# The four pieces of w1 laid out by expert, loaded in another order, and four experts' low parts added by GpSimd earlier

## The edit

w1's pieces become one tensor `w1p` with the four pieces of an expert side by side. The last pair of experts (6, 7) is loaded first, pairs 0 and 1 after the patch projection, pair 2 after the second group of value projections. ScalarE makes the high parts in the order HIGHS. GpSimd adds the low parts of the 64-row pieces of experts 6, 7, 0 and 1 only, ahead of the other low parts; those of experts 2 to 5 go by accumulating DMAs (six in all instead of four). The bias rows of b1 are split in eight rows that lie in the space of the transposed rows, which now wait until they have been copied. Some counts of `idle_work` change.

```diff
 PAIRS = E // 2
-BR = 96
+BR = E
+AH, AL, BH, BL = range(4)
+HIGHS = ((6, AL), (7, AL), (6, BL), (7, BL), (0, AL), (1, AL), (0, BL), (1, BL),
+         (2, AL), (3, AL), (2, BL), (3, BL), (4, BL), (5, BL), (4, AL), (5, AL))
+THIN_POOL = (6, 7, 0, 1)
+LOW_DMAS = 6
 EPS = 1e-5
...
                                   for n in ("qah", "qal", "qbb", "qbl"))
+        with ExitStack() as lent:
             gah, gal, gbb, gbl = (lent.enter_context(nc.sbuf_tensor(n, [P, VGE], F32R))
-        w1ah = sb("w1ah", [P, E, F], F32R)
-        w1al = sb("w1al", [P, E, F])
-        w1bh = sb("w1bh", [P, E, F], F32R)
-        w1bl = sb("w1bl", [P, E, F])
-        b1r = sb("b1r", [BR, E * F // BR])
-        b1h = sb("b1h", [BR, E * F // BR], F32R)
-        b1l = sb("b1l", [BR, E * F // BR], F32R)
+        w1p = sb("w1p", [P, E, 4, F])
+        w1r = w1p.bitcast(F32R)
         starts = [sum(sizes[:i]) for i in range(len(sizes) + 1)]
...
         hnTb = sb("hnTb", [HI + 1, TOKENS])
+        b1r = hnTa[0:BR, 0:F]
+        b1h = hnTb[0:BR, 0:F].bitcast(F32R)
+        b1l = hnTa[32:32 + BR, 0:F].bitcast(F32R)
         wqa = spot[5]
...
             sp.dma_start(scales[E:E + 3, :], bk.partition_broadcast(3)).then_inc(S["s_bk"], 16)
-            sp.dma_start(b1r[:, :], bias1).then_inc(S["d_b1"], 16)
-            def thin_weights(g):
+            sp.dma_start(b1r, bias1).then_inc(S["d_b1"], 16)
+            def first_weights(g):
+                pair = slice(2 * g, 2 * g + 2)
+                sp.dma_start(w1p[:, pair, AL, :], w1[pair, 0:LO, :].rearrange("e p f -> p e f")).then_inc(d_wa[g], 16)
                 for i in range(2):
-                    sp.dma_start(w1bl[i * HI:(i + 1) * HI, 2 * g:2 * g + 2, :],
-                                 w1[2 * g:2 * g + 2, LO:D, :].rearrange("e p f -> p e f")).then_inc(d_wb[g], 16)
-            for g in range(1, PAIRS):
-                thin_weights(g)
+                    sp.dma_start(w1p[i * HI:(i + 1) * HI, pair, BL, :],
+                                 w1[pair, LO:D, :].rearrange("e p f -> p e f")).then_inc(d_wb[g], 16)
+            first_weights(3)
             sp.wait_ge(S["t_sum"], 1)
-            for g in range(PAIRS):
-                sp.dma_start(w1al[:, 2 * g:2 * g + 2, :],
-                             w1[2 * g:2 * g + 2, 0:LO, :].rearrange("e p f -> p e f")).then_inc(d_wa[g], 16)
+            first_weights(0)
+            first_weights(1)
             sp.wait_ge(S["pe_vg"], 2)
-            thin_weights(0)
+            first_weights(2)
...
             pool.wait_ge(S["p_clear"], 2)
-            pool.memset(gbl[HI:P, :].bitcast(F32), 0.0).then_inc(S["p_clear"], 1)
-            pool.wait_ge(S["p_clear"], 3)
-            for i, g in enumerate((gah, gal, gbb, gbl)):
-                pool.memset(g[:, VG:VGE].bitcast(F32), 0.0).then_inc(S["p_clear"], 1)
-                pool.wait_ge(S["p_clear"], 4 + i)
             def low_parts(src_a, src_b, ah, al, bb, bl, high, done):
...
-            def low_of_pair(rows, minus_high, made):
-                pool.wait_ge(S["a_hi"], made)
-                pool.dma_start(rows, minus_high.bitcast(F32), accum_op=ALU.add).then_inc(S["d_lo"], 16)
+            def low_of_pair(g, low, rows):
+                pool.wait_ge(S["a_hi"], HIGHS.index((2 * g + 1, low)) + 1)
+                pool.dma_start(w1p[0:rows, 2 * g:2 * g + 2, low, :], w1p[0:rows, 2 * g:2 * g + 2, low - 1, :],
+                               accum_op=ALU.add).then_inc(S["d_lo"], 16)
             pool.wait_ge(S["d_b1"], 16)
-            pool.tensor_copy(b1h[:, :], b1r[:, :]).then_inc(S["p_b1"], 1)
+            pool.tensor_copy(b1h, b1r).then_inc(S["p_b1"], 1)
             pool.wait_ge(S["p_b1"], 1)
-            pool.tensor_tensor(b1l[:, :], b1r[:, :], b1h[:, :].bitcast(F32), ALU.subtract).then_inc(S["p_b1"], 1)
+            pool.tensor_tensor(b1l, b1r, b1h.bitcast(F32), ALU.subtract).then_inc(S["p_b1"], 1)
             pool.wait_ge(S["p_b1"], 2)
-            low_of_pair(w1al[:, 0:2, :], w1ah[:, 0:2, :], 2)
+            pool.wait_ge(S["t_sum"], 1)
+            pool.memset(gbl[HI:P, :].bitcast(F32), 0.0).then_inc(S["p_clear"], 1)
+            pool.wait_ge(S["p_clear"], 3)
+            for i, g in enumerate((gah, gal, gbb, gbl)):
+                pool.memset(g[:, VG:VGE].bitcast(F32), 0.0).then_inc(S["p_clear"], 1)
+                pool.wait_ge(S["p_clear"], 4 + i)
+            low_of_pair(3, AL, P)
+            low_of_pair(0, AL, P)
             low_parts(wga[:, :], wgb[:, :], gah[:, 0:VG], gal[:, 0:VG], gbb[:, 0:VG], gbl[:, 0:VG], "a_g1", "p_g1")
-            low_of_pair(w1al[:, 2:4, :], w1ah[:, 2:4, :], 4)
...
-            for g in range(2, PAIRS):
-                low_of_pair(w1al[:, 2 * g:2 * g + 2, :], w1ah[:, 2 * g:2 * g + 2, :], 2 * g + 2)
-            for i, e in enumerate((2, 3, 4, 5, 6, 7, 0, 1)):
-                pool.wait_ge(S["a_hi"], E + i + 1)
-                pool.tensor_tensor(w1bl[0:HI, e, :], w1bl[0:HI, e, :], w1bh[0:HI, e, :].bitcast(F32),
+            for e in THIN_POOL:
+                pool.wait_ge(S["a_hi"], HIGHS.index((e, BL)) + 1)
+                pool.tensor_tensor(w1p[0:HI, e, BL, :], w1p[0:HI, e, BL, :], w1p[0:HI, e, BH, :],
                                    ALU.add).then_inc(S["p_lo"], 1)
+            pool.wait_ge(d_wb[2], 32)
+            pool.wait_ge(S["p_lo"], len(THIN_POOL))
+            low_of_pair(1, AL, P)
+            low_of_pair(1, BL, HI)
+            low_of_pair(2, BL, HI)
             for i, b in enumerate((b1h, b1l)):
-                pool.dma_start(w1bl[HI + i:HI + i + 1].rearrange("o e f -> o (e f)").rearrange(
-                    "o (p n) -> o p n", p=BR), b[:, :].bitcast(F32)).then_inc(S["d_bias"], 16)
+                pool.dma_start(w1p[HI + i:HI + i + 1, :, BL, :], b.bitcast(F32)).then_inc(S["d_bias"], 16)
+            low_of_pair(2, AL, P)
...
-            def high_w1(c):
-                e = c % E
-                if c < E:
-                    act.wait_ge(d_wa[e // 2], 16)
-                    act.activation(w1ah[:, e, :], w1al[:, e, :], ACT.Copy, scale=-1.0).then_inc(S["a_hi"], 1)
-                else:
-                    act.wait_ge(d_wb[e // 2], 32)
-                    act.activation(w1bh[:, e, :], w1bl[:, e, :], ACT.Copy, scale=-1.0).then_inc(S["a_hi"], 1)
+            def high_w1(start, stop):
+                for e, low in HIGHS[start:stop]:
+                    if low == AL:
+                        act.wait_ge(d_wa[e // 2], 16)
+                    else:
+                        act.wait_ge(d_wb[e // 2], 32)
+                    act.activation(w1r[:, e, low - 1, :], w1p[:, e, low, :], ACT.Copy, scale=-1.0
+                                   ).then_inc(S["a_hi"], 1)
...
                 act.wait_ge(S["a_wg"], 2)
+                act.wait_ge(S["p_clear"], 3)
                 high_parts(wga[:, :], wgb[:, :], gah[:, 0:VG], gbb[:, 0:VG], gbl[:, 0:VG], "a_g1")
...
-            high_w1(0)
-            high_w1(1)
+            high_w1(0, 5)
             for f in range(2):
                 if f == 0:
+                    high_w1(5, 6)
                     high_rows(0, b7)
                     mixed_weights()
-                    high_w1(2)
-                    high_w1(3)
+                    high_w1(6, 8)
...
             share_values(1)
-            high_w1(4)
+            high_w1(8, 9)
             take_groups(1)
-            high_w1(5)
+            high_w1(9, 10)
             score_exp(0)
-            high_w1(6)
-            high_w1(7)
+            high_w1(10, 12)
             take_weights(0)
-            high_w1(10)
-            high_w1(11)
+            high_w1(12, 14)
             score_exp(1)
             take_weights(1)
-            high_w1(12)
+            high_w1(14, 15)
             for f in range(2):
...
                 if f == 0:
-                    high_w1(13)
+                    high_w1(15, 16)
+                    act.wait_ge(S["d_bias"], 32)
                 act.wait_ge(S["pe_h2T"], 2 * f + 1)
                 act.activation(hnTa[:, cols[f]], (b7, b4)[f], ACT.Copy).then_inc(S["a_hT"], 1)
-            for c in (14, 15, E, E + 1):
-                high_w1(c)
             act.wait_ge(S["pe_vT"], 1)
...
+                dve.wait_ge(S["d_bias"], 32)
                 dve.wait_ge(S["pe_h2T"], 2 * f + 2)
...
-            idle_work(b7, 13)
+            idle_work(b7, 8)
             turn_rows(0, 1, b6, "pe_hT")
...
             shared_values(1)
+            idle_work(b7, 4)
             turn_weights(1)
...
-            idle_work(b1, 4)
+            idle_work(b1, 7)
             turn_rows(0, 3, b0, "pe_h2T")
...
-            pe.wait_ge(S["d_lo"], 16 * PAIRS)
-            pe.wait_ge(S["p_lo"], E)
+            pe.wait_ge(S["d_lo"], 16 * LOW_DMAS)
+            pe.wait_ge(S["p_lo"], len(THIN_POOL))
             pe.wait_ge(S["d_bias"], 32)
...
-                pe.matmul(dst, xan[:, :], w1ah[:, bass.ds(e, 1), fs], start=True, stop=False)
-                pe.matmul(dst, xah[:, :], w1al.bitcast(F32R)[:, bass.ds(e, 1), fs], start=False, stop=False)
```

(16 more changed lines are left out.)

## What the kernel has to compute

```python
def reference(x, ...):
    h = tok_ref(x, gamma, beta, W, b)                 # patches, layer norm, projection to 192
    h = h + attn_ref(_layernorm(h, axis=-1), ...)     # 16 tokens an image, group weights
    h = h + ffn_ref(_layernorm(h, axis=-1), ...)      # experts, below
    return h

def ffn_ref(x, v_w, v_b, gate_w, gate_b, w1, b1, w2, b2, out_w, out_b, bk_scale):
    B, N, D, E, F, K = (2, 512, 192, 8, 768, 2)
    ...
    probs = jax.nn.softmax(x @ gate_w + gate_b, axis=-1)
    topv, topi = jax.lax.top_k(probs, K)
    topv = topv / jnp.sum(topv, axis=-1, keepdims=True)
    comb = jnp.sum(topv[..., None] * jax.nn.one_hot(topi, E, dtype=x.dtype), axis=2)
    h = jax.nn.gelu(jnp.einsum('bnd,edf->bnef', x, w1) + b1)
    y = jnp.einsum('bnef,efd->bned', h, w2) + b2
    ffn_out = jnp.einsum('bne,bned->bnd', comb, y)
    ...
    return ffn_out + bk_scale * spec_out
```

## Where the time went without the edit

| | before |
|---|---|
| time, median of 3 runs | 235.4 us (233.37 to 236.14) |
| profiled execution | 234.53 us |
| its span | 232.7 us |
| TensorE busy | 200.4 us (86%) |
| VectorE busy | 144.3 us (62%) |
| ScalarE busy | 94.6 us (41%) |
| GpSimd busy | 96.3 us (41%) |

### Profiler output for the unedited kernel

One profiled execution on the slowest core, in us unless ns is written; L12 is line 12 of the kernel. 1 busy time (PEld: TensorE's weight loads), 2 busy tenths in 40 slices (PEclk: granted clock), 3 DMA queues, 4 the chain that ended last, 5 costly groups with the idle time before them and its releaser, 6 DMA issues.

```text
span 232.7 us, 4112 instructions
## 1 busy us (share of the span) xinstructions
PE 200.4 (86%) x1173; PEld 172.1 (74%) x1174; DVE 144.3 (62%) x450; ACT 94.6 (41%) x217; POOL 96.3 (41%) x106
## 2 busy tenths in 40 slices
PE   8899999987999569972867999999999999999830
PEld 8899886356878446721356899999999999999730
DVE  5899996796468996389896344444454445454500
ACT  2352261478997444421244033443334333353300
POOL 6000053119002633996653044654565465644250
PEclk9999997699999987596788799999999999999995
DMA  6999998975165859900100412233121422233100
GB/s 194 308 362 410 238 231 229 399 153 102 35 138 101 170 167 390 383 20 0 35 17 21 152 17 43 34 37 48 19 51 19 51 33 42 43 37 44 17 5 5
DMA packets 14051, 27.93 MB, mean 120 GB/s; under 512 B 2953, under 2 KB 8071, under 8 KB 14040
## 3 DMA queue, kind: packets, MB, share of 16 engines
q1 hardware_dynamic: 8312, 20.15, 27.3%
q0 software_dynamic: 4528, 6.84, 17.5%
q10 hardware_dynamic: 1200, 0.79, 1.0%
HBM read 21.42 MB, written 3.54 MB: 107 GB/s over the span
## 4 chain that ended last, share of the span: by engine, by line
PE 56%; DVE 26%; DMA 6%; ACT 4%; issue 4%; SPq 1%; POOL 1%; DVEq 0%; POOLq 0%
PE psE L1425 17%; PE psT L1418 5%; PE psT L1405 3%; DMA attn<-in_mult_w_dram 3%; PE psT L1411 3%; DVE early L764 3%; PE psT L1412 3%; PE psT L1407 3%; PE psT L1406 3%; DVE early L778 3%; DVE early L770 2%; PE bank L1172 2%; DVE qk L1069 2%; DVE shared L1021 1%; PE bank L1446 1%
## 5 line engine op out<-in xcount | busy, mean ns | idle before, releaser
L1425 PE MATMUL psE<-attn,qk 128*128 x240 | 44.9, 338 | 1.0 <-DVE qk L1101 1.0
L1425 PEld LDWEIGHTS psE<-attn,qk 128*128 128x128 f32 x240 | 39.9, 196 | 2.5 <-issue 1.6
L716 ACT ACTIVATE qk<-psT 128x384 f32<-128x384 f32 x40 | 19.2, 479 | 51.2 <-PE psT L1418 49.4
L1101 DVE COPY qk<-psT 128x384 f32<-128x384 f32 x40 | 20.4, 552 | 14.5 <-PE psT L1418 14.5
L1192 PE MATMUL psT<-early,X 128*128 128x193 f32 (+1 forms) x128 | 22.2, 327 | 0.0
L1192 PEld LDWEIGHTS psT<-early,X 128*128 128x128 f32 (+1 forms) x128 | 21.1, 190 | 0.0
L401 POOL TENSOR_TENSOR w1bl<-w1bl,w1bh 64x768 f32<-64x768 f32 x8 | 14.3, 1800 | 11.8 <-ACT w1bh L559 11.8
L1405 PE MATMUL psT<-w1ah,xan 128*128 x40 | 17.7, 443 | 1.3 <-ACT xbh L712 1.2
L449 POOL DMA_INDIRECT xg<-hn_rows,cur x11 | 10.9, 987 | 18.3 <-DVE cur L1119 18.3
L1418 PE MATMUL psT<-cst,qk 128*128 128x128 f32 x120 | 16.3, 272 | 0.0
L524 ACT ACTIVATE early<-X 128x1024 f32<-128x1024 f32 (+1 forms) x8 | 8.5, 1057 | 19.2 <-DVE early L778 9.8
(11 more groups left out here) (342 smaller groups left out, 449.2 us busy)
## 6 DMA issues: line engine op xcount, KB each, us to landing
attn<-in_w_dram SPq DMA_DIRECT2D x8, 576.0 KB, 8.0
X<-in_pixels_dram SPq DMA_DIRECT2D x6, 512.0 KB, 11.5
w1bl<-in_w_dram SPq DMA_DIRECT2D x8, 384.0 KB, 9.7
w1al<-in_w_dram SPq DMA_DIRECT2D x4, 768.0 KB, 8.0
w1al<-w1ah POOLq DMA_DIRECT2D x4, 768.0 KB, 6.5
attn<-in_mult_w_dram SPq DMA_DIRECT2D x6, 480.0 KB, 10.4
X<-in_pixels_dram SPq DMA_DIRECT2D x2, 384.0 KB, 8.2
hn_rows<-hn ACTq DMA_DIRECT2D x2, 384.0 KB, 11.3
```

The lines of the kernel that those rows point to most:

```text
L716: act.activation(hg.rearrange("p (c n) -> p c n", c=FC)[:, :, rows], (b0, b1)[part][:, 0:FH].rearrange("p (n c) -> p c n", c=FC), ACT.Gelu ...
L1101: dve.tensor_copy(hT[:, 3 * part:3 * part + 3, :].rearrange("p c n -> p (c n)"), (b2k, b3)[part][:, 0:FH]).then_inc(S["v_hgT"], 1)
L1425: mm = pe.matmul(b4[:, 0:D], hT[:, c, :], w2s[:, bass.ds(e * FC + c, 1), :], start=(c == 0), stop=(c == FC - 1))
```

## On the chip

Change in run time: +3.7%.

| | before | after |
|---|---|---|
| time, median | 235.63 us | 241.76 us |
| ratio, 95% interval | | 1.0366 (1.0314 to 1.0418) |
| span of the profiled execution | 232.7 us | 239.5 us |
| GpSimd's DMA queue: bytes, share of 16 engines' time | 6.84 MB, 17.5% | 7.63 MB, 21.3% |

The change makes the kernel 3.7% slower.

A forecast was written before the change was run, and what follows sets the result against it. Up to about 119 us a chain of short steps waiting on VectorE, ScalarE and TensorE was taken to bind, then TensorE in the expert loop. 4.3 - 0.5 + 1.0 + 1.0, about 5.8 us gained, gave 229.6 us (226.8 to 232.8).

The forecast's parts named there:

- VectorE freed from GpSimd's additions, 4.3 us: Before about 119 us, four VectorE steps on the chain stop waiting behind GpSimd's additions: 1.03 + 0.70 + 1.21 + 1.37 = 4.3 us back.
- Four go to DMAs: Four GpSimd additions leave the stretch of waiting VectorE steps for DMAs; part of the 4.3 us gain, no DMA cost counted.
- The way to a slower end: Additions at 57 to 65 us stall the group softmax, bias copies behind three accumulating DMAs delay transposed rows: 238 us, chance 0.03.
- Thirteen idle matmuls cut to eight, 2.4 us for the eight, 1.0 us back: Ahead of the projections, 13 idle matmuls (3.83 us) become eight (2.4 us): up to 1.5 us back, 1.0 counted.
- The moved additions stall the group softmax: Additions moved to about 57 to 65 us stall the second half's group softmax a little; 1.0 counted instead of up to 1.5.
- TensorE's clock kept around 83 us, 1.0 us back: TensorE, filled better around 83 us, may keep its clock: 1 us back, an estimate.
- 0.5 us taken by new idle matmuls: New idle work before the second transposition of weights may take back 0.5 us.
- The sum, 5.8 us: Whole kernel: 4.3 - 0.5 + 1.0 + 1.0, about 5.8 us gained; chance of faster by over 1% 0.85.

## Review

### Why the prediction was wrong

The main cause: four of the eight 64-row additions were given to two accumulating DMA transfers, and these hold all 16 DMA engines for about 9.6 us while moving 0.79 MB, just before the bias copies, the load of w2 and the small copy of v, all of which then come late. With these two transfers left out (their low parts not made at all), and nothing else changed but a wait, the kernel took 1.0045 (0.9975 to 1.0114) of the time before, instead of 1.0366 (1.0314 to 1.0418): 7.6 of 8.6 us, give or take 2 us.

- **VectorE freed from GpSimd's additions, 4.3 us.** Right in mechanism and size: four steps that took 5.41 us together took 0.98 us. With the two transfers left out and b1 split later, the kernel ran at 0.9891 (0.9818 to 0.9963), 2.6 us faster than before. That run makes four of the low parts nowhere, so it shows that the gain is there when the additions leave VectorE's stretch, and not that a complete kernel can have it.
- **"Four go to DMAs", at no price.** This is the step that failed. The prediction moved work from a busy engine to one that it took for free and never asked what the DMA engines had to do next. From 80 to 89 us they are full and move 73 to 104 GB/s, where the load of w2 alone ran at 396 GB/s before. The additions on GpSimd cost VectorE about 1 us at each of four places; four of them, made by two DMA transfers, cost the end about 7.6 us. The Trainium skill, in DMA: Bandwidth & Descriptors, section "Issuing engines are not separate DMA queues", says that transfers started by any engine run on the same 16 DMA engines and interleave. The traces agree: v, issued from ScalarE's queue, took 12.7 to 14.7 us on the chain in the two runs in which the bias no longer held it up, while the accumulations of GpSimd's queue and w2 of SyncE's were under way, and 6.8 us with the two transfers left out and b1 split later.
- **The way to a slower end.** The prediction did name the bias copies behind three accumulating transfers, and that is the first place where the chain broke: 13.2 us to land, no compute engine busy from 89 to 92 us. But it gave 3% to a slower end. It treated the wait as a matter of order in a queue, which a row of the trace could have priced: a 768 KB accumulation had 6.5 us to landing in the kernel before. After the change the bias had three transfers ahead of it, issued from 74 to 79 us, with the transposed rows due at 86. And order was not the root. With the bias copies put ahead they landed in 2 to 3 us, the transposed rows were written 6.8 us earlier, and the time stayed at 1.0365 (1.0173 to 1.0556), since v, later on the same engines, took the wait over. With the bias put into other space, so that nobody waits for it, 1.0246 (1.0091 to 1.0400) was left.
- **Thirteen idle matmuls cut to eight, 2.4 us for the eight, 1.0 us back.** Wrong as the change stands: they took 3.52 us. The diff splits b1 in 8 rows of 768 instead of 96 rows of 64, and GpSimd's subtraction, 0.32 us before, took 1.79 us. VectorE's next step took 1.64 us instead of 0.17 behind it, TensorE idled 1.77 us, and the eight matmuls ran at a granted clock of 0.50, 0.44 us each; the thirteen before had begun at half clock too, but ended at full clock (3.83 us, 0.29 us each), and that mean was carried over to the eight. The prediction used the standstill to forecast its gain and did not look for the same thing in the operations that the change makes longer. With b1 split later as well as the two transfers left out, the step took 0.17 us, the eight matmuls 1.90 us, and the time fell from 1.0045 to 0.9891 (the intervals just miss each other). The edit also takes away the wait of the transposed rows for the bias, but without the two transfers the copies landed in 3 to 4 us, ahead of the need, so the 3.6 us are put down to the early split. From VectorE's first step on the token norm's `st` to its reciprocal the traces have 1.05 us before, 2.62 with the change and 1.06 with the later split, and from there to TensorE's next transposition of rows 8.90, 8.89 and 7.32 us: half of it is the standstill, the other half comes where the clock was 1.00 instead of 0.50.
- **The moved additions stall the group softmax.** Two of its steps stood still, 1.04 and 1.58 us where 0.36 us is usual, 1.9 us more together, and more than the half microsecond allowed for. It cost the chain little: the stretch from the transposition of rows to VectorE's next reduction of `ct` took 23.0 us before and 23.2 after.
- **TensorE's clock kept around 83 us, 1.0 us back, and 0.5 us taken by new idle matmuls.** No run shows either. With the two transfers left out and b1 split later, the granted clock was 1.00 from 83 to 86 us, but 0.57 and 0.50 in the two stretches of 3 us behind it, and from the variance to the writing of the last transposed rows it took 8.4 us, where it took 8.2 before. The new idle matmuls do not stand on the chain of that run.
- **The sum, 5.8 us, against 2.6 us in the best run (the two transfers left out, b1 split later).** In that run the stretch from VectorE's first step on `st` (37.66 us; 37.01 before) to the end of the one-hot step (95.54; 100.73 before) is 57.9 us long instead of 63.7, so the 5.8 us are there, partly by luck: the idle matmuls gave more than was forecast and the clock nothing. Most of it is given back at v, which is on the chain for 6.8 us; GpSimd starts on it only 0.7 us earlier than before (102.30 against 102.98). The trace offers a reason that no run tested: the last 128-row accumulation, which had landed at 81 us before, is issued at 83.7 us and lands at 97.8, in the middle of w2's load. That order of loads is part of the change, and the prediction gave it no price either.

What stays open: why a transfer of 64 rows costs so much. The four accumulations of 128 rows in the new layout cost hardly more than in the old one (41.4 against 40.7 us for the whole queue), so the shorter runs are not it. At a full share 128 rows moved 187 GB/s and 64 rows 99, so the rate fell with the rows; a transfer of 64 rows was not run by itself. Open, too, is what v waits for: it is issued from ScalarE's queue behind two copies of normalised rows (384 KB each), and with the change and in every run behind it v landed within about 1 us of the second of them (109.5 and 109.0 us after the change, 102.1 and 102.4 in the best run), so its place in its own queue and the load on the engines are not told apart. That the additions could go back to GpSimd in the same place is refuted: four of them back to back held VectorE for 5.3 us, and the time was 1.0386 (1.0331 to 1.0441).

### What to carry to other kernels

Work that is moved from a compute engine to a DMA is not off the path: price it in time of all DMA engines, from their share and GB/s in the stretch where it lands, and list what is issued behind it, on every queue. When a wait is removed and the time does not move, look at the next transfer on the same engines before the theory is given up. And where one engine stands still behind another's operations, check which of these operations the change makes longer, not only which it takes away.

### What was not expected of the hardware

- Accumulating transfers within SBUF are slow for their bytes: two of 64 rows and 384 KB each took some 9.6 us of all 16 DMA engines, 0.79 MB / 9.6 us = 82 GB/s. Alone and at a full DMA share they moved 99 GB/s (83 to 86 us), and one of 128 rows 187 GB/s (77 to 80 us).
- A VectorE operation with two inputs in SBUF that met four GpSimd additions in a row waited through all that were left, 5.28 us. In an earlier stretch, after the change, one such step got in between two additions (64.23 us, 1.58 us). Steps with one tensor input stood still as well: `var` from `mv` took 1.43 us before, to the end of an addition, and 0.17 us after. The Trainium skill, in SBUF — State Buffer, section "Who interferes with whom", says that a VectorE instruction with two SBUF inputs contends with a GpSimd instruction that reads SBUF. The trace agrees for that kind of step (0.22 us undisturbed, 5.28 us beside the additions).
- TensorE's granted clock in the first norm hung on small things: from 40 to 46 us it was 0.57 before, 0.50 after the change, and 1.00 with b1 split later, where the eight idle matmuls took 1.90 us instead of 3.52. What made it fall in the kernel before, whose gap there was as short as with b1 split later (0.20 us), is not shown.
